# Attention and routed experts on one core: first rows in three groups, eighths of expert outputs, and other places for two pieces of work inside a batch

### What does this kernel compute?

```python
# x: 8 x 512 x 128, 16 heads of 8 in the attention, 8 experts
q, k = rope(q), rope(k)
att = softmax(causal(q @ k.T / sqrt(8)))
x = x + (att @ v) @ W_proj                     # q, k, v from layernorm(x) @ W_attn
xn = layernorm(x)
gates = sinkhorn(clip(xn @ gate_w, 1e-6))      # 8 iterations over tokens and experts, n = 512, e = 8
gv, idx = top_k(gates.T, 64)                   # 64 tokens for each expert
out = einsum(xn[idx], experts) * (gv > 0.5)
y = zeros.at[idx].set(out)                     # where two experts pick one token, the last write stays
return x + y
```

### What does the change do?

- The rows of pairs 2 to 7 of batch 0 are loaded as pairs 2 and 3, then pairs 4 to 7. TensorE waits for the former ahead of slot 1 and for the latter ahead of slot 2 (before, for all of them ahead of slot 1).
- GpSimd clears the two value buffers earlier in the beginning, with a semaphore of their own, and its last subtraction of the beginning waits for the first row maxima.
- The turned and divided outputs ("ot") move from the late part of slots 0 and 2 to the middle of slots 1 and 3. The projection of values moves from slot 1 to slot 0; the transposition of Y and the output projection move one extra later in slot 1. The second layer norm's statistics move to slot 2.
- The expert outputs are made in units of one expert (eighths of a token tile), two of them in one matmul where both are due and the first number is even. Each Sinkhorn step from the third on has 7 eighths instead of 3 quarters.
- The winners are found from the largest key and the largest key among the open ones, which are compared on 32 values per partition; before, all 256 keys were compared and multiplied.

```diff
 STEP = [("w", 8), ("n", 0), ("n", 1), ("v", 0), ("u", 0), ("w", 9), ("x", 0), ("u", 1), ("u", 2),
-        ("mx", 0), ("v", 3), ("u", 3), ("v", 1), ("v", 2), ("u", 4), ("c", 0), ("x", 1), ("u", 5),
+        ("mx", 0), ("v", 3), ("u", 3), ("v", 1), ("v", 2), ("u", 4), ("ot", 0), ("c", 0), ("x", 1), ("u", 5),
         ("c", 1), ("u", 6), ("c", 2), ("x", 2), ("u", 7), ("c", 3), ("c", 4), ("c", 5), ("x", 3),
-        ("ot", 0), ("c", 6), ("u", 8), ("c", 7), ("u", 9), ("x", 4)]
+        ("c", 6), ("u", 8), ("c", 7), ("u", 9), ("x", 4)]
...
-EXTRAS = {(0, 1): ("k", 1), (1, 1): ("yT", -1), (1, 2): ("proj", -1), (1, 3): ("v", 1),
+EXTRAS = {(0, 1): ("k", 1), (0, 3): ("v", 1), (1, 2): ("yT", -1), (1, 3): ("proj", -1),
           (2, 1): ("xnT", 2), (2, 2): ("q", 2), (3, 2): ("xn2T", -1), (3, 3): ("logits", -1)}
...
-STATISTICS2 = (1, "c", 3)
-RSTD2_AT = (2, "x", 0)
+STATISTICS2 = (2, "u", 3)
+RSTD2_AT = (2, "c", 1)
...
-                elif kind == "ot" and s % 2 == 0 and (s > 0 or b > 0):
-                    users.append(("ot", 4 * b + s - 1))
+                elif kind == "ot" and s % 2 == 1 and (s > 1 or b > 0):
+                    users.append(("ot", 4 * b + s - 2))
...
             first_rows(sp, 0, 0, 2)
             sp.wait_ge(first_loaded[0], 32)
-            first_rows(sp, 0, 2, PAIRS)
+            first_rows(sp, 0, 2, 4)
+            first_rows(sp, 0, 4, PAIRS)
...
-                elif isinstance(b, int) and b == 0 and (s, u) == (1, 0):
-                    pe.wait_ge(loaded[0], 32)
-                    pe.wait_ge(loaded[1], 32)
+                elif isinstance(b, int) and b == 0 and (s, u) in ((1, 0), (2, 0)):
+                    pe.wait_ge(first_loaded[0] if s == 1 else loaded[0], 64 if s == 1 else 32)
+                    pe.wait_ge(first_loaded[1] if s == 1 else loaded[1], 64 if s == 1 else 32)
...
-                bank, at = buffer(n, quarter // 2), 2 * C * (quarter % 2)
-                last = pe.matmul(bank[:, at:at + 2 * C], XS[b % 2][:, P * t:P * t + P],
-                                 WEXP[:, 2 * quarter:2 * quarter + 2, :].rearrange("p e o -> p (e o)"),
+                bank, at = buffer(n, first // 4), C * (first % 4)
+                last = pe.matmul(bank[:, at:at + count * C], XS[b % 2][:, P * t:P * t + P],
+                                 WEXP[:, first:first + count, :].rearrange("p e o -> p (e o)"),
                                  start=True, stop=True)
...
+            def experts_next(count):
+                while count > 0:
+                    n, first = made[0] // E, made[0] % E
+                    some = 1 if first % 2 == 1 else min(2, count)
+                    experts_of(n, first, some)
+                    made[0] += some
+                    count -= some
...
                 if SINK_EARLY + i < SINKHORN_ITERS:
                     column_sums(0, SINK_EARLY + i)
-                    experts_next(1 - i)
+                    experts_next(2 - 2 * i)
                 column_sums(1, i)
-                experts_next((4, 5, 3, 3, 3, 3, 3, 3)[i])
+                experts_next((8, 11, 7, 7, 7, 7, 7, 7)[i])
...
-            experts_next(36)
+            experts_next(75)
...
             rstd(1, ln_stats, MV[:, 0:TB], RSTD[:, 0:TB], None, ln_rstd)
+            clear_values(0)
             rstd(2, ln_stats, MV[:, TB:2 * TB], RSTD[:, TB:2 * TB], None, ln_rstd)
             pool.drain()
             normalize_x(0, TB, 1)
+            clear_values(1)
             pool.wait_ge(resid[1], 3)
...
             dve.tensor_reduce(out=KMAX[:, :], in_=KEY[:, :, :], axis=AX.X, op=ALU.max)
+            dve.tensor_tensor(MINE[:, :, :], KEY[:, :, :], OPEN[:, :, :], ALU.mult)
             dve.drain()
-            dve.tensor_scalar(KMAX[:, :], KMAX[:, :], float(E) - 0.5, None, ALU.max)
+            dve.tensor_reduce(out=KMINE[:, :], in_=MINE[:, :, :], axis=AX.X, op=ALU.max)
             dve.drain()
-            dve.tensor_tensor(HARD[:, :, :], KEY[:, :, :], KMAX[:, :].unsqueeze(2).to_broadcast([P, TB * B, E]),
-                              ALU.is_equal)
-            dve.drain()
-            dve.tensor_tensor(W[:, :], HARD[:, :, :].rearrange("p t e -> p (t e)"),
-                              OPEN[:, :, :].rearrange("p t e -> p (t e)"), ALU.mult).then_inc(w_ready, 1)
-            dve.drain()
-            dve.tensor_reduce(out=WON[:, :], in_=W[:, :].rearrange("p (n e) -> p n e", e=E), axis=AX.X, op=ALU.max
-                              ).then_inc(won_found, 1)
+            dve.scalar_tensor_tensor(out=WON[:, :], in0=KMAX[:, :], scalar=float(E) - 0.5, in1=KMINE[:, :],
+                                     op0=ALU.max, op1=ALU.is_equal).then_inc(won_found, 1)
```

More of the change, by code:

```diff
@@ L262, in build @@
         KMAX = sb("KMAX", [P, B * TB])
-        HARD = sb("HARD", [P, B * TB, E])
+        MINE = sb("MINE", [P, B * TB, E])
         OPEN = sb("OPEN", [P, TB * B, E])
-        W = sb("W", [P, TB * B * E])
+        KMINE = sb("KMINE", [P, TB * B])
         BITS = sb("BITS", [P, 3, TB * B])
@@ L301, in build @@
         later_clear = sem("later_buffers_clear")
+        values_clear = sem("value_buffers_clear")
         tables = sem("tables_loaded")
@@ L342, in build @@
         onehot_used = sem("onehot_used")
-        w_ready = sem("weights_of_experts")
         xs_ready = [sem("xn2_even_loaded"), sem("xn2_odd_loaded")]
@@ L388, in first_rows @@
                 queue.dma_start(rows, scratch[w, 0, :, :, h, lo:hi, :].rearrange("s d a t -> (s d) a t")
-                                ).then_inc((first_loaded if lo == 0 else loaded)[w], 16)
+                                ).then_inc((first_loaded if lo < 4 else loaded)[w], 16)
         @block.sync
@@ L645, in one @@
                             values(vb, vpar, vs, i)
-                        elif kind == "ot" and has_values and s % 2 == 0:
-                            out_transposed(vb, vs)
+                        elif kind == "ot" and s % 2 == 1 and (s > 1 or bt.prev):
+                            out_transposed(*((b, s - 2) if s > 1 else (b - 1, 3)))
                         elif kind == "x" and (s, i) in EXTRAS_OF[b]:
@@ L660, in buffer, with experts_of @@
                 return DIRECTB[(n - STORED) % 3][half]
-            def experts_of(n, quarter):
+            def experts_of(n, first, count):
                 b, t = n // TB, n % TB
-                if quarter == 0:
+                if first == 0:
                     pe.wait_ge(xs_ready[b % 2], 16 * (b // 2 + 1))
@@ L670, in experts_of @@
                         pe.wait_ge(chain, selected_by(n - 3))
-                bank, at = buffer(n, quarter // 2), 2 * C * (quarter % 2)
-                last = pe.matmul(bank[:, at:at + 2 * C], XS[b % 2][:, P * t:P * t + P],
-                                 WEXP[:, 2 * quarter:2 * quarter + 2, :].rearrange("p e o -> p (e o)"),
+                bank, at = buffer(n, first // 4), C * (first % 4)
+                last = pe.matmul(bank[:, at:at + count * C], XS[b % 2][:, P * t:P * t + P],
+                                 WEXP[:, first:first + count, :].rearrange("p e o -> p (e o)"),
                                  start=True, stop=True)
-                if quarter == 3:
+                if first + count == E:
                     last.then_inc(y_full, 1)
[L678 to L683, removed]
+            made = [0]
+            def experts_next(count):
[5 more added lines that the diff above has]
+                    count -= some
             for kind, i in STEP:
@@ L691, in _ @@
                     values(B - 1, 1, 3, i)
-            experts_next(2)
+            experts_next(4)
             out_transposed(B - 1, 3)
+            experts_next(1)
             column_sums(0, 3)
             y_transposed(B - 1)
-            experts_next(2)
+            experts_next(4)
             proj(B - 1)
             column_sums(0, 4)
-            experts_next(9)
+            experts_next(19)
             column_sums(0, 5)
-            experts_next(3)
+            experts_next(6)
             xn2_transposed(B - 1)
+            experts_next(4)
+            logits(B - 1)
             experts_next(2)
-            logits(B - 1)
-            experts_next(1)
             for i in range(SINKHORN_ITERS):
@@ L733, in _ @@
                 if j % 2 == 1 and j < 24:
-                    experts_next(1)
-            experts_next(4 * B * TB - step[0])
+                    experts_next(2)
+            experts_next(E * B * TB - made[0])
         @block.scalar
@@ L805, in _ @@
             act.wait_ge(first_loaded[1], 32)
-            first_rows(act, 1, 2, PAIRS)
-            act.wait_ge(later_clear, 4)
+            first_rows(act, 1, 2, 4)
+            first_rows(act, 1, 4, PAIRS)
+            act.wait_ge(values_clear, 2)
             act.wait_ge(first_full, 5)
@@ L928, in _, with clear_values @@
             pool.memset(KZ[0][1][:, :, :].rearrange("p a t -> p (a t)").bitcast(U32), 0).then_inc(built, 1)
+            def clear_values(i):
+                pool.memset(VP[i][:, :], 0.0)
+                pool.drain()
```

(10 more changed lines are left out.)

### What does the profiler show before the change?

How to read it: one execution, slowest core, us unless ns; L and a number is a source line. 1 busy time by engine, 2 the same in 40 slices (tenths; PEclk the granted TensorE clock), 3 DMA queues, 4 the chain that set the end, 5 groups by cost and what they waited for, 6 DMA issues and landing times.

```text
span 439.8 us, 9741 instructions
## 1 busy us (share of the span) xinstructions
PE 398.6 (91%) x3043; PEld 220.0 (50%) x3043; DVE 373.1 (85%) x1567; ACT 297.1 (68%) x550; POOL 250.9 (57%) x423
## 2 busy tenths in 40 slices
PE   5858999999989999999999999999999999989994
PEld 4613443354445444444544454445544457668773
DVE  4888899889798888877887988789899877879987
ACT  1316877788878887786778777878977955345360
POOL 6694676765486557664766666665444421057551
PEclk9975999999999999998999999999999999999999
DMA  5866441171227022610352053217000025659844
GB/s 179 282 150 194 127 91 62 49 156 25 85 72 158 2 95 88 132 65 32 105 113 86 12 150 69 86 49 177 29 0 2 1 75 194 259 204 369 319 153 153
DMA packets 32675, 51.13 MB, mean 116 GB/s; under 512 B 2928, under 2 KB 25008, under 8 KB 31152
## 3 DMA queue, kind: packets, MB, share of 16 engines
q1 hardware_dynamic: 30384, 47.50, 35.9%
q0 software_dynamic: 768, 1.57, 1.4%
q10 hardware_dynamic: 1472, 1.44, 1.2%
HBM read 21.08 MB, written 29.36 MB: 115 GB/s over the span
## 4 chain that ended last, share of the span: by engine, by line
PE 52%; DVE 15%; ACT 15%; POOL 7%; issue 6%; DMA 4%; POOLq 1%; SPq 0%; DVEq 0%
PE PVB L531 12%; PE ROWB L506 11%; ACT YS L782 10%; PE CHB L519 9%; PE MB L571 6%; PE MB L563 3%; PE MB L539 2%; DMA YS<-parts_scratch 2%; PE ROWB L672 2%; POOL YS L924 2%; POOL RES L912 2%; PE CHB L672 2%; POOL RES L908 2%; DVE JUNK L1024 2%; ACT PARTS L776 2%
## 5 line engine op out<-in xcount | busy, mean ns | idle before, releaser
L1024 DVE CUSTOM_DVE_ANT_0 JUNK<-ROWB,TRI 128x384 bf16<-128x384 f32 (+3 forms) x512 | 220.8, 485 | 24.8 <-PE ROWB L506 22.7
L782 ACT ACTIVATE YS<-CHB 128x512 f32<-128x512 f32 x320 | 173.2, 614 | 33.0 <-PE CHB L519 31.9
L924 POOL TENSOR_SCALAR_AFFINE_SELECT YS<-YS 128x256 f32<-128x256 f32 x256 | 102.1, 409 | 116.6 <-ACT YS L782 111.0
L506 PE MATMUL ROWB<-YS 96*128 96x384 bf16 (+3 forms) x512 | 122.1, 312 | 6.7 <-DMA YS<-parts_scratch 5.1
L519 PE MATMUL CHB<-YS 104*128 104x384 bf16 (+3 forms) x512 | 117.2, 305 | 7.0 <-ACT YS L782 5.5
L531 PE MATMUL PVB<-YS,VP 128*32 128x512 f32 (+3 forms) x1024 | 96.4, 446 | 0.9 <-POOL YS L924 0.7
L506 PEld LDWEIGHTS ROWB<-YS 96*128 96x128 bf16 x512 | 43.6, 99 | 79.2 <-DVE MX L1024 42.1
L519 PEld LDWEIGHTS CHB<-YS 104*128 104x128 bf16 x512 | 45.5, 99 | 38.0 <-ACT YS L782 17.6
L776 ACT ACTIVATE PARTS<-RES 128x512 bf16<-128x512 f32 x48 | 30.4, 634 | 23.5 <-POOL RES L912 11.7
L1024 DVE DVE_READ_ACCUMULATOR2_ANT MX<- 128x1 f32 x512 | 42.2, 82 | 0.0
L531 PEld LDWEIGHTS PVB<-YS,VP 128*32 128x32 f32 x1024 | 27.1, 109 | 30.1 <-issue 16.6
(11 more groups left out here) (146 smaller groups left out, 466.8 us busy)
## 6 DMA issues: line engine op xcount, KB each, us to landing
expert_outputs<-YS SPq DMA_DIRECT2D x24, 512.0 KB, 3.9
YS<-parts_scratch SPq DMA_DIRECT2D x28, 384.0 KB, 7.3
parts_scratch<-PARTS SPq DMA_DIRECT2D x16, 384.0 KB, 2.7
parts_scratch<-PARTS SPq DMA_DIRECT2D x16, 256.0 KB, 2.3
X<-in_x SPq DMA_DIRECT2D x8, 256.0 KB, 3.7
xn_scratch<-XN2S SPq DMA_DIRECT2D x8, 256.0 KB, 2.1
XS<-xn_scratch SPq DMA_DIRECT2D x8, 256.0 KB, 3.6
parts_scratch<-PARTS SPq DMA_DIRECT2D x15, 128.0 KB, 1.7
```

The source lines that it names most:

```text
L506: last = pe.matmul(ROWP[BANK[u]][:, col:col + keys], QP[par][0:ROWS_K, pair, P * qb:keys], KZ[par][i % 2][0:ROWS_K, pair, 0:keys], start=T ...
L782: act.activation(PT[s % 2][:, c, :], CH[BANK[c]], ACT.Exp).then_inc(exp_done, 1)
L924: pool.affine_select(out=v, in_=v, pattern=[[0, 2], [1, P]], compare_op=ALU.is_ge, fill=0.0, base=0, channel_multiplier=-1).then_inc(causa ...
L1024: last = dve.tensor_tensor_reduce(out=JUNK[BANK[u]][:, col:col + n], in0=ROWP[BANK[u]][:, col:col + n], in1=TRI[:, T - n:T], scale=1.0, sc ...
```

### How long did it take before?

| what | value |
|---|---|
| time, median of 3 | 439.9 us (438.58 to 441.66) |
| profiled execution, its own time | 441.55 us |
| span of the profiled execution | 439.8 us |
| PE busy | 398.6 us (91%) |
| DVE busy | 373.1 us (85%) |
| ACT busy | 297.1 us (68%) |
| POOL busy | 250.9 us (57%) |
| mean granted TensorE clock | 0.977 |
| chain that ended last | PE 52%, DVE 15%, ACT 15%, POOL 7%, issue 6%, DMA 4% |

### Faster or slower?

Change in run time: +0.85%.

The kernel after takes 443.59 us (median, 441.74 to 446.41) against 439.68 us (438.58 to 441.66) for the kernel before: the ratio is 1.0085, with a 95% interval from 1.0057 to 1.0114. It is slower by 0.85%, where faster was forecast.

A forecast was written before the change was run, and what follows sets the result against it. TensorE was taken to bound the attention, VectorE the Sinkhorn steps, selection and last chain; 1.4 + 1.8 + 0.6 = 3.8 us off 439.9 us gave 436.1 us, range 432.3 to 440.2 us.

The forecast's parts named there:

- 1.4 us in the beginning: Ahead of slot 1: TensorE's 1.58 us idle wait for rows goes and later TensorE work ends earlier, taken as 1.4 us.
- 1.8 us in the attention: Seven batches of attention: moved pieces avoid waits and even out TensorE's and ScalarE's work, 1.8 us in all.
- 0.6 us at the end: Winners: found earlier by a 0.18 us step and nearly one 0.42 us pass, with gaps; the chain behind keeps 0.6 us.
- no neighbour that brings a wait for VectorE: Attention: "ot" waited 0.63 us in slot 2 for VectorE to read projected queries from the shared bank; not in slots 1, 3.
- the low granted clock of the beginning: Beginning: TensorE busy 10.24 of 10.4 us at granted clock 0.54, near 1.2 GHz, so work starting earlier ends earlier.
- strongest way to the other side: Attention: later Y work and early "ot" hold the bank, delaying exponentials 0.3 us in 28 slots: 444.5 us; over 1% slower: 0.12.
- better balance: Attention: value projection goes from slot 1 to slot 0, which lost an "ot", making TensorE's and ScalarE's work more even.
- 0.25 us per batch: Attention: gain per batch after new waits are paid, 1.8 us over seven batches, where 0.63 each would be 4.4 us.
- a period between slots 0 and 1: Attention: TensorE busy 9.65 of 10.10 us in one slot 0-to-1 period, so little can be had per slot.

### Why was the prediction wrong?

The forecast was 436.1 us, from 1.4 us in the beginning, 1.8 us in the attention and 0.6 us at the end. The time is 443.59 us, against 439.68 us before.

**The main cause: a collision in the last slot of the attention.** The prediction held that "ot", the piece in which TensorE transposes the outputs of eight heads into a shared PSUM bank and VectorE then divides them, has in its new slots, 1 and 3, no neighbour that brings a wait for VectorE. That is the step that failed: TensorE's half of the piece did not wait, but VectorE's half did, and it holds the bank. In slot 3 of the last batch the first Sinkhorn step stands on VectorE right ahead of the division. The transposed outputs lie in the shared PSUM bank for the 2.4 us of that step, the next user of the bank waits, and with it TensorE for 2.32 us; behind the wait TensorE's granted clock falls from 1.00 to 0.50 for a few microseconds in which it is busy all the time. In the profiled execution the windows from 352 to 356 and from 356 to 360 us have 0.65 and 0.92, which is 0.35 x 4 + 0.08 x 4 = 1.7 us of full clock lost; in another execution of the same kernel, 444.0 us long, they have 0.60 and 0.55, which is 3.4 us. So the place costs 4.0 to 5.7 us. From the mark of this slot (its transposition of row maxima) to the last clipping of logits the two executions took 28.3 and 29.8 us, against 24.4 us in the one with the Sinkhorn step moved behind the division. With nothing but the Sinkhorn step moved behind the division, the kernel took 439.04 us, against 445.15 us for the unchanged one on the same chip: 6.1 us less (4.6 us less than its median in the first measurement, 443.59 us). The longer of the two executions of the unchanged kernel has another low stretch far behind, after the winners, and is 1.6 us longer there, so what exceeds 5.7 us need not be this place. And a bare wait of 2.23 us at the same time in a kernel with all the old places took it from 437.51 to 442.28 us, 4.8 us more, with the same kind of low stretch behind it. The two together show both links: order to wait, and wait to clock. The kernel before with the change of places alone took 445.02 us; everything but the places took 437.51 us.

**The clock was left out of the sum.** The prediction used the low granted clock of the beginning, but gave a new wait no price beyond its length. Its own strongest way to the other side was slower too (444.5 us), but by another mechanism, 0.3 us in each of 28 slots, 8.4 us in all, and that did not happen: the steady batches became shorter. That it lies near the measured time is luck, the more so as 444.5 is the forecast of 436.1 us plus 8.4 and so still counts all the gains, the 1.8 us of the attention too, that this way takes away. The Trainium skill ("TensorE: Matmul & The Clock Gate", Part 1) states that the gate passes either half or all of the clock's pulses, 1.2 or 2.4 GHz, and that activity releases it. The traces agree: granted clocks of 0.50 and 1.00 in whole windows, values between them only where a window holds both.

**The beginning: the right wait, but filled with dearer work.** The idle 1.58 us ahead of slot 1 did go, and slot 0 began 1.04 us earlier; by the next slot 0.2 us was left, not 1.4. The prediction counted the move of the value projection as better balance. But in batch 0 slot 0 is the slot at half clock, where the projection takes 2.02 us; at full clock in slot 1 it took 1.11 us, and slot 1 became no shorter without it (9.90 us before, 9.99 after). With the projection put back for batch 0 alone, in the kernel without the collision, slot 0 shrank from 10.9 to 8.8 us, slot 1 did not grow, and the time fell from 439.04 to 436.95 us. Not all of this is the projection's own time. Four traces have the same granted clock of 0.57 from 24 to 44 us. Among them slot 0 takes 9.91 us without the projection (the kernel before) and 10.59 to 10.86 us with it, so it costs 0.7 to 0.95 us. The rest is clock. Full clock came near 39 us in the trace with the projection put back, and a further low stretch near 51 to 56 us, 1.7 us of full clock, stands in three of the four traces that have the projection in slot 0 and in none of the four that have it in slot 1. Whether its place brings these about was not tried apart from its time.

**The middle: right in direction, and too small.** 0.25 us per batch were forecast; the batches went from 41.47 to 40.91 us, 0.56 us each. But this holds only where all extras are there. With batch 0 and the last batches in, the places are no gain even without the collision: 439.04 us with them and 437.51 us without. In batch 0 it is the value projection in slot 0, and slot 3 of that batch too takes 9.90 us instead of 9.12, in all five traces in which "ot" stands in the new slots. In the last two batches (from 280 to 345 us) the kernel after lost 1.5 us of its lead, 1.3 us of it in batch 6; that the missing projections of a further batch leave slot 2 with too little and slot 3 with too much was not tried alone. The prediction took TensorE's slack from 10.10 us that it called a period between slots 0 and 1; they lie inside slot 1 of batch 3, which takes 10.75 us from mark to mark.

**The end: right in size, with a new wait that was not foreseen.** The search for the winners took 2.01 us instead of 2.69 us, 0.7 us less where 0.6 were forecast, and the work behind it kept this (17.2 us instead of 17.6 to the end of the span). But with its work drawn forward TensorE stands idle for 2.55 us behind the winners in all six traces with eighths. In four of them full clock followed, in two half clock for 3.4 us, and there the work behind the winners took 18.7 and 18.8 us. The seventh eighth in each Sinkhorn step cost nothing: the column sums begin 2.05 us apart as before. In the timeline of TensorE of after, one such step:

```profile
386.95 0.43 PE L623 MATMUL MB<-PROD,ONES 128*128 128x64 f32 x2
387.23 1.51 PE L673 MATMUL CHB<-WEXP,XS 128*128 128x256 f32 x6
388.58 0.38 PE L673 MATMUL ROWB<-WEXP,XS 128*128 128x128 f32 x2
389.00 0.43 PE L623 MATMUL MB<-PROD,ONES 128*128 128x64 f32 x2
```

The gap ahead of the column sums that before had 0.26 us is full now. With all places old, these parts and the beginning together are a gain of 2.2 us, near the 2.0 us forecast for them.

### What carries over to other kernels?

When a piece of a periodic order moves, go through the slots that are not periodic, the first and the last, and write down for each what stands ahead of the piece on the engine that has to empty its bank: the gain is summed over the middle, but the ends can take it all back. Price a wait of the engine with the gated clock by its length and the half-clock stretch that may stand behind it, here 4.8 us for 2.23 us. And do not move work of that engine out of a slot that has idle time for it into one at half clock: the projection took 2.02 us there instead of 1.11, and the slot that it left became no shorter.

### What did the runs show of the hardware?

- An idle time of TensorE of 2.2 to 2.3 us inside the attention, in an otherwise busy stretch, was followed by half clock in every trace that has it, four of four (windows from 352 us at 0.50 to 0.65). The four traces without it (before, the step behind the division, all places put back, the projection put back) have full clock there.
- It is no fixed price. An idle time of 2.55 us behind the winners, with TensorE busy before and after it, stands in six traces and was followed by half clock in two, where the eight matmuls behind it took 3.6 and 3.4 us instead of 1.97. Those two are among the four that had half clock near 352 us; what decides it stays open.
- How long the clock then stays low differs between executions of one kernel: 1.7 and 3.4 us of full clock were lost in two traces of the kernel after, and its executions fall into groups at 442, 443.7, 445.3 and 446.3 us, with mean clocks of 0.975, 0.970, 0.966 and 0.963.
- Low stretches of the same size (1.7 us of full clock lost) also come with no long wait ahead of them, as at 199 us in the trace of before, where TensorE was busy for 3.97 of the 4 us from 197 us on; what brings these about stays open.
